# Five weight chunks, three input buffers and a two-engine one-hot in the prologue of a routed two-layer kernel on 8 cores

**Trace summary.** One profiled execution on the slowest core, in us unless ns is written; L12 is line 12 of the kernel. 1 busy time (PEld: TensorE's weight loads), 2 busy tenths in 40 slices (PEclk: granted clock), 3 DMA queues, 4 the chain that ended last, 5 costly groups with the idle time before them and its releaser, 6 DMA issues.

```text
span 2652.3 us, 44817 instructions; the slowest of 8 cores (2641.3 to 2652.3 us)
## 1 busy us (share of the span) xinstructions
PE 2449.3 (92%) x17369; PEld 1633.3 (62%) x17369; DVE 566.0 (21%) x1079; ACT 695.6 (26%) x1496; POOL 822.2 (31%) x804
## 2 busy tenths in 40 slices
PE   2357999999999999999999999999999999996887
PEld 2334666666666666666666666666666666663333
DVE  4750111111111111111110100111101011103887
ACT  4511222222222222222222222222222222222443
POOL 0012333333333333333333333333333333212331
PEclk9768999999999999999999999999999999998999
DMA  7588149537911693259213941781395111027993
GB/s 228 160 171 159 45 104 181 123 75 139 182 45 53 131 183 78 67 103 212 71 37 69 192 112 46 133 184 40 91 175 108 37 33 53 25 90 235 309 319 136
DMA packets 147025, 327.24 MB, mean 123 GB/s; under 512 B 82035, under 2 KB 82419, under 8 KB 130052
## 3 DMA queue, kind: packets, MB, share of 16 engines
q0 software_dynamic: 112928, 211.79, 40.6%
q1 hardware_dynamic: 33892, 112.59, 12.1%
HBM read 1428.30 MB, written 68.16 MB: 564 GB/s over the span
## 4 chain that ended last, share of the span: by engine, by line
PE 86%; DVE 3%; DMA 3%; another core or an unknown queue 2%; issue 2%; ACT 2%; DVEq 0%; SPq 0%; ACTq 0%; POOL 0%; POOLq 0%
PE P L517 40%; PE Y L534 40%; PE Y L566 3%; DMA ln<-lnst 1%; DMA xbuf<-x 1%; PE T L498 1%; DVE stats L645 1%; PE Y L570 1%; DVE stats L910 1%; DVE xt L906 1%; DVE xt L902 0%; ACT tln L1056 0%; PE Y L488 0%; ACT hT L991 0%
## 5 line engine op out<-in xcount | busy, mean ns | idle before, releaser
L517 PE MATMUL P<-xT,W 128*128 128x256 bf16 x9984 | 1145.4, 273 | 0.9 <-DVE xT L843 0.9
L534 PE MATMUL Y<-W,hT 128*128 128x512 bf16 x4992 | 1128.2, 379 | 0.0
L517 PEld LDWEIGHTS P<-xT,W 128*128 128x128 bf16 x9984 | 975.9, 98 | 164.8 <-issue 1.2
L326 POOL DMA_INDIRECT W<-wcat,idx_w x532 | 552.8, 1039 | 1347.1 <-PE Y L534 720.3
L1028 ACT ACTIVATE hT<-P,b 128x256 bf16<-128x256 f32 x1248 | 523.9, 471 | 1690.9 <-PE P L517 1678.3
L534 PEld LDWEIGHTS Y<-W,hT 128*128 128x128 bf16 x4992 | 488.4, 98 | 522.6
L843 DVE COPY xT<-T 128x1024 bf16<-128x1024 bf16 x78 | 53.9, 691 | 1258.7 <-PE T L498 1257.5
L852 DVE TENSOR_TENSOR ysb<-Y,b 128x512 f32<-128x512 f32 x156 | 100.6, 687 | 460.1 <-PE Y L534 460.1
L862 DVE COPY W<-stage 128x4096 bf16<-128x4096 bf16 x76 | 92.9, 1223 | 236.6 <-PE Y L534 172.6
L566 PE MATMUL Y<-wqT,tlT 128*128 128x512 bf16 x512 | 124.4, 387 | 0.0
L309 POOL DMA_INDIRECT xg<-ln,idx_x x78 | 75.2, 964 | 87.2 <-DMA ln<-lnst 66.4
(11 more groups left out here) (145 smaller groups left out, 659.2 us busy)
## 6 DMA issues: line engine op xcount, KB each, us to landing
ys<-ysb SPq DMA_DIRECT2D x78, 512.0 KB
xbuf<-x SPq DMA_DIRECT2D x32, 512.0 KB, 7.3
W<-wcat POOLq DMA_DIRECT2D x8, 2048.0 KB, 39.2
xt<-x SPq DMA_DIRECT2D x32, 512.0 KB, 9.9
W<-wcat,idx_w POOLq DMA_INDIRECT x532
ln<-lnst SPq DMA_DIRECT2D x8, 1024.0 KB, 9.3
kst<-fk SPq DMA_DIRECT2D x16, 512.0 KB
y<-ysb SPq DMA_DIRECT2D x16, 512.0 KB
```

Source lines behind the costliest of these rows:

```text
L326: g.indirect_dma_start(W[c][:, half * 4096:(half + 1) * 4096], None, wcat_d, bass.IndirectOffsetOnAxis(ap=whalf(u, c, half), axis=0), boun ...
L517: ins = pe.matmul(P[q % 3][:, fl % 2 * BT:(fl % 2 + 1) * BT], W[c][:, k * CF + fl * 128:k * CF + (fl + 1) * 128], xT[u % 2][:, k * BT:(k + ...
L534: ins = pe.matmul(Y[2 * s + m][:, :], hT[n % 3][:, fj * BT + s * 128:fj * BT + (s + 1) * 128], W[c][:, 4096 + fj * D + m * 512:4096 + fj * ...
```

**Timings so far.**

| what | value |
|---|---|
| time, median of 3 runs | 2656.88 us (2652.5 to 2657.18) |
| the profiled execution's own time | 2653.82 us |
| its span, slowest core (all cores) | 2652.3 us (2641.3 to 2652.3) |
| mean granted TensorE clock by core | 0.976 to 0.978 |
| busy: TensorE / VectorE / ScalarE / GpSimd | 92% / 21% / 26% / 31% |
| first expert matmul of unit 0 starts | 190.43 us |
| DMA engines busy, 140 to 160 us / 190 to 240 us | 1.03 / 1.03 |
| TensorE busy, 240 to 262 us | 4.46 of 22 us |

**Computes.**

```python
def attn_ref(x, gate_w, w1, b1, w2, b2):          # here a mixture of 8 experts, top 2
    w = softmax(x @ gate_w)
    topk_w, selected = top_k(w, 2);  topk_w /= topk_w.sum(-1)
    h = gelu(x @ w1[e] + b1[e])                   # D 1024 -> F 4096, per expert e
    y = h @ w2[e] + b2[e]                         # F 4096 -> D 1024
    return sum over the two experts of topk_w * y
def ffn_ref(x, kernel, bias, a, b):
    return x @ int4(kernel) + bias + (x @ a) @ b
x = x + attn_ref(layernorm(x), ...)
x = x + ffn_ref(layernorm(x), ...)
```

**Change tried.** The input buffer goes from two chunks to three (8 to 12 tiles in flight). The weights' first loads go from "four at 24 tiles, four after the first gathers" to "three at 20 tiles, two at 32 tiles, three after the first gathers". `routing` is cut into `choose` and `place`, one chunk apart; all `hots` come behind the last statistics. Of a one-hot row (512 columns) VectorE makes the low 256 columns; the high 256, which said `iota == hi`, are made by ScalarE as `relu(1 - |iota - hi|)`, one Abs per row and one Relu per eight rows. TensorE's `ranks` come three tiles later and its `table` calls all behind the last logits, with `ranks(3)` between the first two. The first part of `tables` is now `units`, ahead of `hots(2)`. In unit 0 VectorE copies `xT` of unit 1 before the `stage` copies, and the gather of `stage` for unit 2 moves from c = 2, 3 to c = 6, 7.

```diff
-        xbuf = [put(f"xbuf{i}", 4096, F32, 64 + 16 * i) for i in range(2)]
+        xbuf = [put(f"xbuf{i}", 4096, F32, 48 + 16 * i) for i in range(3)]
 # gpsimd
-            g.wait_ge(ln_done, 24)
-            for c in range(4):
+            g.wait_ge(ln_done, 20)
+            for c in range(3):
+                first_weights(c)
+
+            g.wait_ge(ln_done, NSB)
+            for c in range(3, 5):
                 first_weights(c)
             g.wait_ge(idxx_done, 1)
...
-            g.wait_ge(ln_done, NSB)
             g.wait_ge(ptr_done, NSB)
-            for c in range(4, NC8):
+            for c in range(5, NC8):
                 first_weights(c)
...
-                    if c in (2, 3) and v + 1 < NU:
-                        g.wait_ge(stage_done[c - 2], v)
-                        gather_stage(v + 1, c - 2)
+                    s0 = 2 if u else 6
+                    if c in (s0, s0 + 1) and v + 1 < NU:
+                        g.wait_ge(stage_done[c - s0], v)
+                        gather_stage(v + 1, c - s0)
 # sync
-            for i in range(8):
+            for i in range(12):
                 x_load(i)
...
-            for i in range(8, NSB):
-                y.wait_ge(ln_done, i - 7)
+            for i in range(12, NSB):
+                y.wait_ge(ln_done, i - 11)
                 x_load(i)
                 if i % 4 == 3:
-                    ln_store(i // 4 - 2)
+                    ln_store(i // 4 - 3)
+            ln_store(5)
             ln_store(6)
             ln_store(7)
 # tensor
+                    if i % 8 == 0:
+                        pe.wait_ge(high_done, 2 * b + i // 8 + 1)
                     pe.wait_ge(hot_done, n + 1)
...
-                if i >= 12 and i % 8 == 4:
+                if i >= 15 and i % 8 == 7:
                     ranks(i // 8 - 1)
-                if i >= 19 and i % 8 == 3:
-                    table(i // 8 - 2)
             logits(NSB - 1)
-            table(2)
+            table(0)
             ranks(3)
+            table(1)
             pe.wait_ge(carry_done, 5)
             pe.matmul(PR[0][:, 128:136], oneb[:, :], carry_bf[:, :], start=True, stop=True).then_inc(count_done, 1)
+            table(2)
             table(3)
 # vector, in hots(b)
+                own.sig(v.tensor_scalar(nhi[m][:, :], hii[0][:, :], -1.0, None, ALU.mult))
+                v.tensor_scalar(nhi[m + 1][:, :], hii[1][:, :], -1.0, None, ALU.mult).then_inc(nhi_done, 2)
...
-                    v.tensor_scalar(hot[i][:, 256:512], iota[:, :], hi, None, ALU.is_equal).then_inc(hot_done, 1)
 # vector, the order
                 if k >= 3 and k % 2 == 1:
-                    routing(k // 2 - 1)
+                    choose(k // 2 - 1)
                 if k >= 4 and k % 2 == 0:
-                    hots(k // 2 - 2)
+                    place(k // 2 - 2)
+            hots(0)
+            place(2)
+            choose(3)
+            hots(1)
+            place(3)
+            units()
             hots(2)
-            routing(3)
             hots(3)
             tables()
 # scalar
+            def high(b):
+                s.wait_ge(nhi_done, 2 * (b + 1))
+                if b == 0:
+                    s.wait_ge(iota_in, 16)
+                for h in range(2):
+                    if b:
+                        s.wait_ge(table_done, 16 * b - 8 + 8 * h)
+                    for i in range(8 * h, 8 * h + 8):
+                        own.sig(s.activation(hot[i][:, 256:512], iota[:, :], AF.Abs,
+                                             bias=nhi[b % 2 * 2 + i % 2][:, i // 2:i // 2 + 1], scale=1.0))
+                    own.wait()
+                    r = stage[:, h * 4096:(h + 1) * 4096].rearrange("p (a c) -> p a c", a=8)[:, :, 256:512]
+                    s.activation(r, r, AF.Relu, bias=cst[:, C_S + 1:C_S + 2], scale=-1.0).then_inc(high_done, 1)
...
             prologue_lnT(NSB - 1)
+            high(0)
             second_weight(3)
+            for b in range(1, 4):
+                high(b)
```

More of the change, by code:

```diff
@@ L199, in build_program @@
         loi = [sb(f"loi{j}", [128, 8], I32) for j in range(2)]
-        hif = [sb(f"hif{j}", [128, 8], F32) for j in range(2)]
+        nhi = [sb(f"nhi{j}", [128, 8], F32) for j in range(4)]
         lof = [sb(f"lof{j}", [128, 8], F32) for j in range(2)]
@@ L228, in build_program @@
         ones_in = sem("ones_in")
-        x_in = [sem(f"x_in{i}") for i in range(8)]
+        x_in = [sem(f"x_in{i}") for i in range(12)]
         ln_out = [sem(f"ln_out{i}") for i in range(4)]
@@ L262, in build_program @@
         hot_done = sem("hot_done")
+        nhi_done = sem("nhi_done")
         sel_done = sem("sel_done")
@@ L287, in build_program @@
         e2_done = sem("e2_done")
+        high_done = sem("high_done")
         gelu_done = sem("gelu_done")
@@ L397, in x_load @@
             def x_load(i):
-                y.dma_start(xbuf[i // 4 % 2][:, i % 4 * D:(i % 4 + 1) * D], x_d[i * 128:(i + 1) * 128, :]
-                            ).then_inc(x_in[i % 8], 16)
+                y.dma_start(xbuf[i // 4 % 3][:, i % 4 * D:(i % 4 + 1) * D], x_d[i * 128:(i + 1) * 128, :]
+                            ).then_inc(x_in[i % 12], 16)
             y.dma_start(cst[:, :], consts_d).then_inc(cst_in, 16)
             y.dma_start(identb[:, :], identb_d).then_inc(cst_in, 16)
-            for i in range(8):
+            for i in range(12):
                 x_load(i)
@@ L586, in tensor_program @@
                     logits(i - 1)
-                if i == 12:
+                if i == 15:
                     pe.wait_ge(tri_in, 32)
-                if i >= 12 and i % 8 == 4:
+                if i >= 15 and i % 8 == 7:
                     ranks(i // 8 - 1)
-                if i >= 19 and i % 8 == 3:
-                    table(i // 8 - 2)
             logits(NSB - 1)
-            table(2)
+            table(0)
             ranks(3)
+            table(1)
             pe.wait_ge(carry_done, 5)
             pe.matmul(PR[0][:, 128:136], oneb[:, :], carry_bf[:, :], start=True, stop=True).then_inc(count_done, 1)
+            table(2)
             table(3)
@@ L642, in stats_of @@
                 for s in range(4):
-                    v.wait_ge(x_in[(4 * k + s) % 8], 16 * (k // 2 + 1))
+                    v.wait_ge(x_in[(4 * k + s) % 12], 16 * ((4 * k + s) // 12 + 1))
                     for h in range(2):
                         own.sig(v.bn_stats(st[:, s * 12 + h * 6:s * 12 + h * 6 + 6],
-                                           xbuf[k % 2][:, s * D + h * 512:s * D + (h + 1) * 512]))
+                                           xbuf[k % 3][:, s * D + h * 512:s * D + (h + 1) * 512]))
                 own.wait()
@@ L658, in stats_of, with choose @@
                                        ALU.mult, ALU.mult).then_inc(nmr_done, 1)
-            def routing(b):
+            def choose(b):
                 lg = g3(LG[b % 2][:, 0:64])
@@ L702, in routing, with place @@
                 own.wait()
+            def place(b):
+                sh3, sh23 = g3(sh[:, :]), g3(sh2[:, :])
+                o = [oh[j][:, b * 64:(b + 1) * 64] for j in range(2)]
                 v.wait_ge(e2_done, b + 1)
@@ L731, in hots @@
                     v.wait_ge(iota_in, 16)
-                else:
-                    v.wait_ge(table_done, 16 * b)
                 for j in range(2):
@@ L738, in hots @@
                 own.wait()
+                m = b % 2 * 2
+                if b >= 2:
+                    v.wait_ge(high_done, 2 * (b - 1))
+                own.sig(v.tensor_scalar(nhi[m][:, :], hii[0][:, :], -1.0, None, ALU.mult))
+                v.tensor_scalar(nhi[m + 1][:, :], hii[1][:, :], -1.0, None, ALU.mult).then_inc(nhi_done, 2)
                 for j in range(2):
-                    own.sig(v.tensor_copy(hif[j][:, :], hii[j][:, :]))
                     own.sig(v.tensor_copy(lof[j][:, :], loi[j][:, :]))
@@ L744, in hots @@
                     s, j = i // 2, i % 2
-                    lo, hi = lof[j][:, s:s + 1], hif[j][:, s:s + 1]
+                    lo = lof[j][:, s:s + 1]
+                    if b and i % 8 == 0:
+                        v.wait_ge(table_done, 16 * b - 8 + i)
                     v.tensor_scalar(hot[i][:, 0:128], iota[:, 0:128], lo, 128.0 * (8 * b + s),
@@ L748, in hots, with units @@
                     v.tensor_scalar(hot[i][:, 128:256], iota[:, 0:128], lo, cst[:, C_PS:C_PS + 1],
-                                    ALU.is_equal, ALU.mult)
-                    v.tensor_scalar(hot[i][:, 256:512], iota[:, :], hi, None, ALU.is_equal).then_inc(hot_done, 1)
-            def tables():
+                                    ALU.is_equal, ALU.mult).then_inc(hot_done, 1)
+            def units():
                 uw = lambda ap: ap.unsqueeze(1).to_broadcast([128, NU, 8])
@@ L796, in tables @@
                 own.wait()
+            def tables():
                 v.wait_ge(table_done, 2 * NSB)
@@ L948, in vector_program @@
                     y_rows(u - 1)
-                if u + 1 < NU:
+                if u and u + 1 < NU:
```

(15 more changed lines are left out.)

**Forecast.** The prediction took TensorE to bound the experts' stage and the change to act on two waits in the first 260 us: 13 + 11 = 24 us, so 2633 us, between 2617 and 2648.

**Effect.** The edit saved 1.2% of the run time.

The changed kernel took 2624.32 us in the median (2616.93 to 2630.27, 4 runs), the kernel before 2655.66 us beside it: a ratio of 0.9882, 95% interval 0.9853 to 0.9912, so 31 us faster, where 24 us was forecast. Executions in which one die ran at a visibly lower clock are left out of all ratios and gains.

The account below looks back on a forecast made before the run.

Parts of the forecast that it names:

- The second wait: End of unit 0: TensorE stands 19.1 us for unit 1's stage tile behind W4 to W7; forecast to fall to about 6 us.
- a little less still since xT of unit 1 is copied first: End of unit 0: copying xT first takes TensorE's wait slightly below the forecast 6 us; no size of its own given.
- 13 us a chunk: Weight queue ahead of unit 1's stage tile: one chunk fewer lands the tile 13 us sooner after the gathers.
- which their idle share covers: Prologue: the fifth chunk costs the DMA engines 13 us, covered by their idle share of the first 100 us.
- The first wait: Before unit 0, waiting for its gathers, which left at 180 us: indices forecast at about 165 us, 11 us earlier.
- My sum: Whole kernel: the gains at the two waits, 13 + 11 = 24 us, giving 2633 us.
- With three input buffers and the one-hot rows out of the way.: Prologue: ScalarE's pace of 9 us a chunk can set the normalisation, ending it at about 110 us instead of 140.
- The way to the other side: Prologue: weights at 20 tiles starve x loads; indices about 190 us, second wait gives at most 5 us; about 2666 us; slower 0.06.

**Why the prediction was right in direction and short by 7 us.**

The kernel became 31 us faster (ratio 0.9882, interval 0.9853 to 0.9912). The main cause is the order in which the engines take up work that they had before: with that order alone, no third buffer, no shifted weight chunk and no one-hot columns on ScalarE, the kernel became 26 us faster, a ratio of 0.9901 (0.9868 to 0.9934), whose interval overlaps that of the whole change. Of these 26 us, one reordered pair of copies at the end of unit 0 gave 16 us when tried alone; the rest is the order in the prologue, which was not tried without that pair.

**The second wait, priced at 13 us by the shorter weight queue.** TensorE stood 19.1 us at the end of unit 0, and I let it shrink by one weight chunk fewer ahead of unit 1's stage tile. On core 2 unit 0 took 18.2 us less (267.48 - 188.60 = 78.9 us, then 60.7 us). The term that was mis-sized is "a little less still since xT of unit 1 is copied first": this was the larger part. In the kernel before, VectorE's queue held two stage copies, which waited for a DMA until 249.8 and 255.6 us (core 1), ahead of two xT copies of 0.7 us; the transposes that the first of these reads were done by 224.5 us. TensorE could not transpose the second half, and stood with up and down products of unit 0 undone. With the xT copies first (and the stage gather of unit 2 moved to c = 6, 7, as in the diff), the kernel took 16 us less (ratio 0.9939, 0.9914 to 0.9963) and unit 0 took 66.4 us on core 2, while on core 1 the stage copy started only 1.0 us earlier than it had. The rest, 66.4 - 60.7 = 5.7 us, goes with the shifted weight chunk: not a wait for the stage tile but one for W7, the unit's last weight chunk (3.2 us), and slower matmuls behind it.

**The shifted chunk as such.** My "13 us a chunk" was near the truth: with the fifth chunk in the prologue and nothing else changed, TensorE's longest wait for xT fell by 8 to 13 us on four cores (from 16.3 to 8.4 us on core 4). My "which their idle share covers" holds only with the new order. Alone, the chunk moved the first gather, which waits for the stores of normalised rows, back by 8 to 20 us on these cores, and the time did not move (ratio 1.0027, 0.9992 to 1.0063).

**The first wait, priced at 11 us.** Unit 0 started 13.2 us earlier on core 2 (15.1 us from slowest core to slowest core). I had the indices at 165 us, they came at 163.0 us, which is partly luck, for two terms were off against each other. The indices came 71 us behind the last statistics, where I had 65 us (and it had been 51 us); but these statistics ended at 92 us, where my 165 - 65 puts them at 100 us, and normalisation ended at 103 us, not 110. Within the tail ScalarE stood 9.3 us before the third one-hot block for VectorE, which did the unit arithmetic first. The gather left 1.3 us after the indices, where it had left 2.8 us after them on core 2 and 4.6 us on core 1: the stores, issued earlier, were no longer the last to land. My sum counted from the indices at 176 us and not from the gathers, which had left at 180 us.

**"With three input buffers and the one-hot rows out of the way."** I named both and the runs tell them apart. The buffer alone, added to the kernel before, let unit 0 start 5.6 us earlier on core 2, and gave nothing clear of noise at the end (ratio 0.9991, 0.9971 to 1.0012). With the new order and two buffers, all one-hot columns on VectorE, the last normalisation was issued at 99.8 us on core 2 (99.8 to 103.6 us over the cores), where it was 101.8 us in the changed kernel and 139.4 us before: the order alone does it. Two buffers in the changed kernel, with the weights issued at 24 tiles, started unit 0 at 175.2 us like three (175.4 us). What held the normalisation was VectorE's queue, 17 to 18 us busy of 20 in the stretches with one-hot rows. Before the last statistics it made two one-hot blocks of about 10 us, and stood 10.8 us (3.8 us after the change) for an exponential in the middle of `routing`. These two, 20 and 7 us, are the larger part of the 37.6 us by which the last normalisation moved, and the waits for x fell from 25.3 to 16.1 us; but that is arithmetic between overlapping waits, and how much each gives alone was not tried.

**The ScalarE one-hot columns**, the part with the most new code, bought nothing. With them back on VectorE the ratio was the same, 0.9882, and the tail was 57.3 us instead of 61.2 us. ScalarE needs 8 x 0.41 + 2.0 = 5.3 us for half a block, and TensorE waited 27.5 us in all for its rows, where it waited 14.2 us for one-hot rows with all of them on VectorE. The Trainium skill, page "ScalarE: Activation LUTs", section "Rules for kernel authors", budgets about 0.3 us and 0.83 ns an element for one ACTIVATE, which makes an estimate of 2.0 us for 2,048 columns; the trace agrees, with 2.002 us. The same section advises VectorE for relu and such, and the tail of 57.3 instead of 61.2 us agrees.

**The way to the other side**, weights at 20 tiles that starve the x loads at about 2666 us, is real and only one step away. With two buffers and the weights at 20 tiles the last x chunk, issued 1.6 us behind 6 MB of weights, held the chain of work for 40.5 us, of which VectorE itself stood 33.3 us. Normalisation ended at 136 to 141 us and the indices came at 195 to 201 us, close to the 135 and 190 us of that forecast, but unit 0 took 17 us less on core 2, where I had allowed 5 us, so the kernel took 0.9990 (0.9965 to 1.0015) of the time before, and not more. The third buffer earns its place in this kernel by letting the x loads be issued before those weights. The Trainium skill, page "DMA: Bandwidth & Descriptors", section "Queues, rings and completion order", says that a DMA engine goes round between the queues it has work for. The x tiles did land, 7 to 9 us apart, in the time in which the weights moved, so the trace agrees that they share, and it also shows that sharing is no protection.

**What to carry to other kernels.**

Before pricing a long DMA wait, read what stands behind the waiting instruction in its engine's queue: here a 0.7 us copy behind a 60 us wait cost 16 us, half of the whole gain. Where one engine makes statistics for another, keep long side work, and steps that need an answer from that other engine, out from between them. Place a bulk load by what is issued around it, and test such a part together with its neighbours: the fifth chunk alone moved the first gather by 8 to 20 us and the third buffer alone the start of unit 0 by 6 us, and neither moved the time clear of noise.

**What the runs showed of the hardware.**

- Loads of x in float32 and stores of `ln`, issued by SyncE, moved 309 to 314 GB/s at a DMA share of 0.94 to 1.0 (20 to 60 us of the changed kernel); weight chunks, read as float32 and written as bf16, moved 168 to 180 GB/s (counted as written) at a share of 1.0 (100 to 140 and 180 to 220 us). By these rates a chunk of 2 MB holds the engines about 12 us.
- Four x tiles of 0.5 MB queued beside three such chunks came 7 to 9 us apart (two buffers, weights at 20 tiles).
- An Abs of 128x256 bf16 on ScalarE took 0.493 us as a row and 0.41 us in a run of eight; a Relu of 128x2048 took 2.002 us.
- A short stand of TensorE costs more than itself. With only the order changed, the 32 matmuls right behind the 3.5 us wait for W7 took 5.32 us on core 2, at a mean granted clock of 0.68, between its two levels of 1.2 and 2.4 GHz, where such a group takes 3.66 us at 1.0. In the kernel before, the eight transposes and 32 matmuls behind the 19.1 us stand took 1.01 and 6.07 us, at a mean granted clock of 0.58, where such groups take 0.61 and 3.66 us at 1.0.
